# Grouped-query attention interleaved with the next chunk's projections, and probabilities turned by products over 128 rows

**Profiler page.** How to read it: one execution, slowest core, us unless ns; L and a number is a source line. 1 busy time by engine, 2 the same in 40 slices (tenths; PEclk the granted TensorE clock), 3 DMA queues, 4 the chain that set the end, 5 groups by cost and what they waited for, 6 DMA issues and landing times. The chain is left out here.

```text
span 5147.1 us, 86811 instructions
## 1 busy us (share of the span) xinstructions
PE 3979.0 (77%) x34338; PEld 3128.6 (61%) x34338; DVE 3367.1 (65%) x3447; ACT 1434.8 (28%) x2628; POOL 1246.0 (24%) x670
## 2 busy tenths in 40 slices
PE   0379888998888978766767766778978888786888
PEld 0267666776676867654444444445757767675777
DVE  8854546445564664566999999995666556665444
ACT  1432223222221004312444444441022222222000
POOL 2321323223230000001556555650002212120000
PEclk9788777887778989876999999998986677777999
DMA  0310000000020000000000000001010000002000
GB/s 24 148 66 26 19 18 17 26 26 18 15 111 18 0 0 0 9 0 37 34 34 33 34 33 34 33 0 72 0 49 2 1 2 2 1 2 78 17 17 25
DMA packets 18176, 139.61 MB, mean 27 GB/s; under 512 B 3772, under 2 KB 4424, under 8 KB 6504
## 3 DMA queue, kind: packets, MB, share of 16 engines
q1 hardware_dynamic: 17896, 135.48, 6.8%
HBM read 109.65 MB, written 24.76 MB: 26 GB/s over the span
## 5 line engine op out<-in xcount | busy, mean ns | idle before, releaser
L325 PE MATMUL banks<-arena 128*128 128x260 bf16 x4864 | 1360.9, 280 | 170.3 <-DVE arena L379 103.0
L326 PE MATMUL banks<-arena 128*128 128x260 bf16 x4864 | 1351.9, 278 | 0.0
L327 PE MATMUL banks<-arena 128*128 128x260 bf16 x4864 | 1351.1, 278 | 0.0
L1579 POOL TENSOR_TENSOR arena<-arena 128x1040 f32<-128x1040 f32 x256 | 629.3, 2458 | 1296.6 <-POOLq L1507 868.4
L1677 PE MATMUL banks<-arena 128*128 128x260 f32 x2048 | 572.1, 428 | 219.9 <-DVE arena L1612 219.1
L325 PEld LDWEIGHTS banks<-arena 128*128 128x128 bf16 x4864 | 477.0, 98 | 291.3 <-issue 156.4
L1677 PEld LDWEIGHTS banks<-arena 128*128 128x128 f32 x2048 | 408.3, 208 | 380.6 <-DVE arena L1612 314.9
L1600 DVE TENSOR_TENSOR_SCAN arena<-banks,arena 128x1040 f32<-128x1040 f32 x256 | 591.7, 2312 | 8.6 <-issue 5.3
L326 PEld LDWEIGHTS banks<-arena 128*128 128x128 bf16 x4864 | 483.8, 99 | 110.8 <-issue 0.9
L1640 ACT ACTIVATE banks<-arena 128x256 f32<-128x256 f32 x1024 | 425.8, 463 | 375.6 <-DVE arena L1600 375.6
L327 PEld LDWEIGHTS banks<-arena 128*128 128x128 bf16 x4864 | 476.0, 98 | 83.8
(11 more groups left out here) (233 smaller groups left out, 5243.9 us busy)
## 6 DMA issues: line engine op xcount, KB each, us to landing
arena<-bc_scratch SPq DMA_DIRECT2D x8, 4160.0 KB, 13.7
arena<-h_scratch SPq DMA_DIRECT2D x16, 1040.0 KB, 5.0
arena<-in_qkv_w SPq DMA_DIRECT2D x12, 1024.0 KB, 4.9
h_scratch<-arena SPq DMA_DIRECT2D x1, 8320.0 KB, 22.3
out_h<-arena SPq DMA_DIRECT2D x8, 1040.0 KB, 3.9
arena<-in_base_w SPq DMA_DIRECT2D x8, 1024.0 KB, 8.1
h_scratch<-arena SPq DMA_DIRECT2D x7, 1040.0 KB, 4.6
arena<-h_scratch SPq DMA_DIRECT2D x1, 7280.0 KB, 21.3
```

The source lines that it names most:

```text
L325: pe.matmul(out, w_of(k, 0), x_of(k, 0), start=first and k == 0, stop=False)
L326: pe.matmul(out, w_of(k, 0), x_of(k, 1), start=False, stop=False)
L327: mm = pe.matmul(out, w_of(k, 1), x_of(k, 0), start=False, stop=last and k == kts - 1)
L1579: g.tensor_tensor(st[i % ST], ux[:, m, :].unsqueeze(1).broadcast_to([P, UN, CT]), words(BC_AT + slot * BC_W + q * UW, UN, CT), ALU.mult).t ...
```

**Starting point.**

- time, median of 3 runs (lowest to highest): 5146.03 us (5141.68 to 5153.02)
- time of the profiled execution, and its span: 5148.83 us, 5147.1 us
- PE, DVE, ACT, POOL busy, of the span: 77%, 65%, 28%, 24%
- granted TensorE clock over the span: 0.844
- the turn of the probabilities, line 759, both attentions: TensorE idle before it, ended by line 695 on GpSimd: 94.0 us
- the same between 3900 and 4700 us (grouped-query layer): 0.0 us
- residual of the last group of two chunks in a row (line 1902) begins at: 4122.48 us, 4231.81 us

**Reference program.**

```python
h = h + _L0_attn_ref(_layernorm(h), qkv_w, qkv_b, out_w, out_b)   # 32 heads of 32, causal, rotary q and k
...
h = h + _L3_attn_ref(_layernorm(h), wq, bq, wk, bk, wv, bv)       # 32 query heads, 8 key/value heads
h = h + _L3_ffn_ref(_layernorm(h), ...)

def _L3_attn_ref(x, wq, bq, wk, bk, wv, bv):
    xq = (x @ wq + bq).reshape(B, S, H, D)
    xk = (x @ wk + bk).reshape(B, S, KV, D)
    xv = (x @ wv + bv).reshape(B, S, KV, D)
    q, k = _rope(xq, cos, sin), jnp.repeat(_rope(xk, cos, sin), REP, axis=2)
    v = jnp.repeat(xv, REP, axis=2)
    scores = jnp.einsum('bqhd,bkhd->bhqk', q, k) / jnp.sqrt(jnp.float32(D))
    probs = jax.nn.softmax(scores, axis=-1)
    return jnp.einsum('bhqk,bkhd->bqhd', probs, v).reshape(B, S, E)
```

**Patch.** In both softmax attentions the probabilities of 65 rows are turned by an ordinary f32 product with the identity, contracted over 128 rows whose rows 65 to 127 are zeroed once, in place of the transpose over 65 rows. In the grouped-query layer the projections of chunk c+1 are cut into pieces (a quarter of a projection tile, a rotary product, a layernorm sum, a turn of values), and a list made at build time puts the pieces between the attention steps of chunk c, in 60 slots. The first chunk's projections come before the loop; the last chunk's attention has nothing between its steps. Projections have one PSUM bank in place of four, the rotary and layernorm sums one, turned probabilities one in place of two. The rotary turn is now two products that add up in PSUM (GpSimd scales by cosine and sine before them); ScalarE takes the high part of the result and of the normalized chunk, VectorE the low parts.

```diff
+        s_all = [words((s_at, s_at + GH * S, rt_at)[i], QT, QT, S) for i in range(SB)]
...
                 for j in range(4):
-                    mm = pe.transpose(PS[0:S, 5 + u % 2, j * S:(j + 1) * S], s_buf[g % SB][:, j, u, :],
-                                      const("ident", S)[:, 0:S])
+                    mm = pe.matmul(PS[0:S, 5 + u % 2, j * S:(j + 1) * S], s_all[g % SB][:, j, u, :], ident[:, 0:S],
+                                   start=True, stop=True)
...
-                clear_rest(v, pt_all[0], pt_all[1], v_all[0], v_all[1])
+                clear_rest(v, pt_all[0], pt_all[1], v_all[0], v_all[1], s_all[0], s_all[1])
...
+        NQ7, NR7, TAIL = 12, 10, 2
+        q0_at, k0_at, vT7, raw_at = o, o + CW, words(o + CW + 2 * CT, 2, CT), o + CW + 4 * CT
+        q1_at, k1_at = STAGE_AT, STAGE_AT + CW
+        s3_at = k1_at + 2 * CT
...
+        assert o + 96 <= XS1_AT
...
+        g_ps, r_ps = PS[:, 7, 0:CT], PS[:, 0, 0:CT]
+        pt_ps, o_ps = PS[0:S, 5, 0:QT * S], PS[:, 6, 0:QT * S]
+        fill = []
+        for m in range(NQ7):
+            fill += [("gemm", m, i) for i in range(4)]
+            if 1 <= m <= NR7:
+                fill.append(("rope", m - 1, 0))
+            if m == 3:
+                fill.append(("mean", 0, 0))
+            if m == 7:
+                fill.append(("var", 0, 0))
+        fill += [("turn", 0, 0), ("turn", 1, 0)]
+        cost = dict(gemm=0.68, rope=0.9, mean=0.45, var=0.45, turn=0.85)
+        gaps = []
+        for i in range(GROUPS + TAIL):
+            tail = i >= TAIL
+            gaps += [0.75 if i < GROUPS else 0.0] + ([0.45, 0.75, 0.75, 0.75, 0.3] if tail else [0.0] * 5)
+        whole = sum(gaps) + sum(cost[x] for x, _, _ in fill)
+        sched, at, now = [], 0, 0.0
+        for j, piece in enumerate(gaps):
+            now += piece
+            here = []
+            while at < len(fill) and (now < whole * (j + 1) / len(gaps) or j == len(gaps) - 1):
+                here.append(fill[at])
+                now += cost[fill[at][0]]
+                at += 1
+            sched.append(here)
+        assert at == len(fill)
...
+        def r_free(pe, what, m, d):
+            who, k = r_before[what, m]
+            if who == "rope":
+                pe.wait_ge(QV.sem, QV.at(f"lo{k}", d))
+            elif who == "mean":
+                pe.wait_ge(LV.sem, LV.at("center", d))
+            elif who == "var":
+                pe.wait_ge(LV.sem, LV.at("n1", d))
+            elif (what, m) == ("rope", 0):
+                round_before(pe, QA, f"vt{k}", d)
+            else:
+                pe.wait_ge(QA.sem, QA.at(f"vt{k}", d))
+        def project_p(pe, d, p, what, m, i):
+            if what == "gemm":
+                w, f = (w_q, m) if m < KT else (w_k, m - KT) if m < NR7 else (w_v7, m - NR7)
+                if i == 0:
+                    if m == 0:
+                        pe.wait_ge(SX.sem, SX.prev("lo", d))
+                        round_before(pe, QA, f"ev{NQ7 - 1}", d)
+                    else:
+                        pe.wait_ge(QA.sem, QA.at(f"ev{m - 1}", d))
+                for k in (2 * i, 2 * i + 1):
+                    for w_part, x_part in ((0, 0), (0, 1), (1, 0)):
+                        mm = pe.matmul(g_ps, w[:, k, w_part, f * P:f * P + P], xs[p][:, x_part, k, :],
+                                       start=k == 0 and w_part + x_part == 0, stop=k == KT - 1 and w_part == 1)
+                if i == 3:
+                    mm.then_inc(QP.done(f"gemm{m}"), 1)
+            elif what == "rope":
+                r_free(pe, what, m, d)
+                pe.wait_ge(QG.sem, QG.at(f"sin{m}", d))
+                pe.matmul(r_ps, ident, tcos[m % 2], start=True, stop=False)
+                pe.matmul(r_ps, const("rotate"), tsin[m % 2], start=False, stop=True).then_inc(QP.done(f"rope{m}"), 1)
+            elif what == "turn":
+                r_free(pe, what, m, d)
+                pe.wait_ge(QA.sem, QA.at(f"ev{NQ7 - 1}", d))
+                for b in (2 * m, 2 * m + 1):
+                    for f in range(2):
+                        col = b % 2 * 256 + f * P
+                        mm = pe.transpose(PS[0:S, 0, col:col + P], vT7[:, f, b * S:(b + 1) * S], ident)
+                mm.then_inc(QP.done(f"turn{m}"), 1)
+            elif what == "mean":
+                LP.here = 0
+                r_free(pe, what, m, d)
+                pe.wait_ge(LV.sem, LV.at("sum", d))
+                pe.matmul(r_ps, mean_w, s1, start=True, stop=True).then_inc(LP.done("mean"), 1)
+            else:
+                r_free(pe, what, m, d)
+                pe.wait_ge(LV.sem, LV.at("sumsq", d))
+                pe.matmul(r_ps, mean_w, s2, start=True, stop=True).then_inc(LP.done("var"), 1)
+        def project_a(a, d, p, what, m, i):
+            if what == "gemm" and i == 3:
+                a.wait_ge(QP.sem, QP.at(f"gemm{m}", d))
+                if m < NR7:
+                    if m >= 2:
+                        a.wait_ge(QG.sem, QG.at(f"sin{m - 2}", d))
+                    else:
+                        round_before(a, QG, f"sin{NR7 - 2 + m}", d)
+                    dst, b = raw[m % 2], bias("q_b", m) if m < KT else bias("k_b", m - KT)
+                else:
+                    round_before(a, QP, "turn1", d)
+                    dst, b = vT7[:, m - NR7, :], bias("v_b", m - NR7)
+                a.activation(dst, g_ps, ACT.Identity, bias=b).then_inc(QA.done(f"ev{m}"), 1)
+            elif what == "rope":
+                a.wait_ge(QP.sem, QP.at(f"rope{m}", d))
+                dst = qs7[p][:, m] if m < KT else ks7[p][:, m - KT]
+                a.activation(dst[:, 0], r_ps, ACT.Copy).then_inc(QA.done(f"hi{m}"), 1)
+            elif what == "turn":
+                a.wait_ge(QP.sem, QP.at(f"turn{m}", d))
+                a.activation(v7[p][:, 2 * m:2 * m + 2, :].rearrange("p b w -> p (b w)"), PS[0:S, 0, :], ACT.Copy
+                             ).then_inc(QA.done(f"vt{m}"), 1)
+            elif what == "mean":
+                ln_a1(a, d, sq2)
+            elif what == "var":
+                ln_a2(a, d, r_ps)
+        def project_g(g, d, what, m, i):
+            if what == "gemm" and i == 3 and m < NR7:
+                g.wait_ge(QA.sem, QA.at(f"ev{m}", d))
+                if m >= 2:
+                    g.wait_ge(QP.sem, QP.at(f"rope{m - 2}", d))
+                else:
+                    round_before(g, QP, f"rope{NR7 - 2 + m}", d)
+                for x, dst in (("cos", tcos), ("sin", tsin)):
+                    g.tensor_tensor(dst[m % 2].rearrange("p (b s) -> p b s", b=CB),
+                                    raw[m % 2].rearrange("p (b s) -> p b s", b=CB),
+                                    const(f"{x}_q" if m < KT else f"{x}_k").unsqueeze(1).broadcast_to([P, CB, S]), ALU.mult
+                                    ).then_inc(QG.done(f"{x}{m}"), 1)
+        def project_v(v, d, p, nxt, what, m, i):
+            if what == "rope":
+                v.wait_ge(QA.sem, QA.at(f"hi{m}", d))
+                dst = qs7[p][:, m] if m < KT else ks7[p][:, m - KT]
+                v.tensor_tensor(dst[:, 1], r_ps, dst[:, 0], ALU.subtract).then_inc(QV.done(f"lo{m}"), 1)
+            elif what == "mean":
+                ln_v2(v, d, nxt, r_ps)
+            elif what == "var":
+                ln_v4(v, d, r_ps)
+                ln_v5(v, d)
+        def split_a7(a, d, p):
+            a.wait_ge(LV.sem, LV.at("out", d))
+            a.activation(xs[1 - p][:, 0], xn, ACT.Copy).then_inc(QH.done("hi"), 1)
+        def split_v7(v, d, p):
+            v.wait_ge(QH.sem, QH.at("hi", d))
+            v.tensor_tensor(xs[1 - p][:, 1], xn, xs[1 - p][:, 0], ALU.subtract).then_inc(SX.done("lo"), 1)
...
+                def attend(c, slot, nxt):
                     V.here = 0
-                    n = c
-                    c1 = following(v, c)
-                    ln_v1(v, n, h_chunk(c1))
-                    for m in range(NR7):
-                        rope_v(v, c, m)
-                        if m == 3:
-                            ln_v2(v, n, h_chunk(c1))
-                        if m == 6:
-                            ln_v3(v, n, sq)
-                    for g in range(GROUPS + LAG + 1):
-                        if 0 < g <= GROUPS:
-                            soft_sum(v, c, g - 1)
-                        if g > LAG:
-                            done = g - LAG - 1
-                            b, half = done // 2, done % 2
-                            dst = h_chunk(c)[:, half * 4:half * 4 + 4, b * S:(b + 1) * S]
-                            v.wait_ge(PE.sem, PE.at(f"O{done}", c))
-                            v.tensor_tensor(dst, PS[:, 7, 0:4 * S].rearrange("p (j t) -> p j t", j=4), dst, ALU.add
-                                            ).then_inc(V.done(f"ctx{done}"), 1)
-                        if g < GROUPS:
-                            soft_top(v, c, g, False)
-                        if g == 2:
-                            ln_v4(v, n)
-                        if g == 3:
```

(209 more changed lines are left out.)

61 lines of the change are left out of this document (59 added, 2 removed).

**Effect.** New time over old: 1.0052, so slower.

| | before | after |
|---|---|---|
| time, median (lowest to highest) | 5149.66 us (5141.68 to 5154.57, 6 runs) | 5173.22 us (5164.12 to 5184.40, 6 runs) |
| ratio, with its 95% interval | | 1.0052 (1.0041 to 1.0063) |
| profiled execution, span | 5148.83 us, 5147.1 us | 5184.40 us, 5182.6 us |
| granted TensorE clock over the span | 0.844 | 0.895 |

The change made the kernel 0.5% slower. The profiled execution of after is the longest of its six, 11 us above the median, so differences between the two traces run some 10 us too high in total.

What follows compares the result with a forecast made beforehand. TensorE was taken to bound the grouped-query layer's chunk of 109.3 us. Savings of 107 us there and 25 us in the first attention gave a forecast of 5015 us, range 4900 to 5100 us.

Steps and rivals of the forecast that it cites:

- 107 in the grouped-query layer: Grouped-query layer: seven steady chunks save 15 us each by filling TensorE's waits with the next chunk's projections, 107 us.
- the dearer turns: First attention: turning probabilities by product costs 4 x 0.2 us more in each of 64 groups, 51 us at full clock.
- the interleaving lifts the clock: Grouped-query layer: TensorE filled with the next chunk's projections stays dense and near the full clock.
- The price of the work in a chunk, 87 us: Steady grouped-query chunk: projections 37 us, ten more rotary products about 6, eight attention groups 44, together 87 us.
- "About 7" us a chunk: Grouped-query chunk: single PSUM banks and longer operations ahead of ScalarE's copies add about 7 us to 87, making 94.
- First projections alone and last attention alone for the price of one chunk: Grouped-query layer's ends: first projections and last attention, not interleaved, together cost what one chunk did before.
- A gain of 25 us in the first attention: First attention: turns get dearer, but TensorE idles 94.0 us for GpSimd and may get more clock; 25 us gained, uncertain.

**Why the prediction was wrong.**

The forecast was 5015 us, a gain of 131 us: 107 in the grouped-query layer and 25 in the first attention. Measured was 5173.22 us, a loss of 0.5%. By the two traces, whose difference runs some 10 us high, the forecast missed 92 us in the grouped-query layer (15.0 us gained), 49 us in the first attention (24.4 us lost) and 28 us in the last layer.

The main cause is in two parts, each shown by a run. First, the gain was mostly not there: the grouped-query layer fell only from 885.5 to 870.5 us, because TensorE waited in the interleaved chunks for a copy that stood behind the layernorm's square on ScalarE. With the square moved back the kernel took 5119.66 us, about 55 us less. Second, a loss as large as the one measured came from a layer that the change does not touch: the last layer grew from 482.9 to 510.7 us because its TensorE loop lay at another place in the instruction stream. With 32 instructions ahead of that loop, in idle time, the changed kernel took 5147.05 us, level with before (ratio 1.0007); with 232 ahead of the same loop the kernel before took 5163.37 us (ratio 1.0047).

A further 40 us were left lying in the grouped-query layer: with transposes in that layer alone the kernel took 5129.70 us. This is no miss of the sum, which had the dearer turns in it; what the forecast did not ask is whether the interleaving needs them, and it does not.

Point by point:

- **That the interleaving lifts the clock** was right: 0.73 to 0.93 over the layer. It is the interleaving that does it: with transposes over 65 rows in it the clock was still 0.91. The sum took the full clock, which is a little too high.
- **The price of the work in a chunk, 87 us,** was about right: a turn as a product takes 0.62 us where 0.6 was forecast, and TensorE is busy 89.10 us in a chunk whose longest wait is gone.
- **"About 7" us a chunk for single banks and for the longer operations ahead of the copies on ScalarE** is the step that failed most: the term was mis-sized. A chunk of 94 us was forecast, 102.8 was measured, 62 us over seven chunks; the overhead on the 87 us was 15.8 us and not 7. The mechanism was named and its size was off: one wait alone, the copy behind a 1.94 us square that itself waits for VectorE, was 6.34 us, and a chunk was 7.3 us longer by it, the clock being lower too (0.95 against 0.98). With that wait gone the chunk took 95.5 us.
- **The loop was not in the sum.** Two of the seven interleaved chunks begin with the jump back to the loop's start and take 112 us where their neighbours take 102.8, 19 us in all. Both gaps at its start are put down to issue, with no releaser; from the timeline of PE of the kernel after:

```profile
4087.44 0.39 PE L2215 MATMUL banks<-arena 32*65 32x65 bf16 x18 [4.36 <-issue]
4090.78 0.73 PE L2215 MATMUL banks<-arena 32*65 32x65 bf16 x30 [2.94 <-issue]
```

  No run took the loop away. That these 9 us are instruction fetch is not shown; it is read from the same double gap as in the last layer, and from the 4 packets that the instruction queue moved from 4082 to 4095 us, where later in the chunk it moved about one in 10 us.
- **First projections alone and last attention alone for the price of one chunk** was nearly right, 8 us too low: up to the first interleaved chunk's end 178.5 us, less 102.8 for that chunk, plus 57.6 for the last attention, is 133.3 us; the first chunk before, with the start of the layer, took 125.0.
- **A gain of 25 us in the first attention** was wrong, and on the wrong side. The forecast let the dearer turns hide in the 94.0 us that TensorE idles for GpSimd ahead of them, or be paid by the clock. The wait stayed, at 98.6 us: the turns come behind it and lengthen what follows. The turns grew from 163.0 to 228.1 us busy; the higher clock (0.86 against 0.80) gave back 16 us at the value products and some 28 at the others, so that TensorE's busy time grew by 21 us. With the transposes put back there the kernel took 5152.29 us, about 18 us less.
- **The last layer was taken as unchanged.** The profile of before could not show it: there the loop is fetched once (7 packets of the instruction queue) and no jump back shows a gap above 0.3 us put down to issue.

The four losses undone one at a time (the wait behind the square, the products in the grouped-query layer, the place of the last layer's loop, the products in the first attention) are worth about 55, 40, 23 and 18 us; together they would be 136 us, and the kernel would then be near 5037 us, 22 above the forecast. That they add up was not tried, and 40 of them are a saving that the forecast did not count on.

**What to carry to other kernels.**

When work of two chunks is interleaved, the order on the helper engines counts as much as that on TensorE: a long operation that waits for a third engine, queued ahead of a short copy that TensorE needs, stops TensorE for nearly its whole wait (here 6.34 us in a chunk), and the lower clock adds to it. If interleaving already keeps TensorE dense, a form of an operation that costs more only to look denser is pure loss (here 40 us); price each change alone. And when a layer with identical instructions changes its time, look at the idle time put down to issue at its loop's start and at the instruction queue's packets before looking for a cause in the data or the clock.

**What the runs showed of the hardware.**

- The last layer, with the same TensorE loop, ran in 477 to 485 us or in 503 to 512 us by the loop's place alone. Three cases appeared: fetched once (7 packets of the instruction queue, about 16 KB each by 0.11 MB over 7; 482.5 and 484.7 us); fetched in every round with one gap of 1.6 to 2.0 us at the jump back (35 packets, 477.0 us); fetched in every round with a second gap of 3.1 to 4.3 us ten products later (34 or 35 packets, five traces). In the changed kernel the gaps at three jumps sum to 16.6 of the 27.8 us that the layer lost. The rest goes with the clock: behind the jumps products came 0.22 us apart in place of 0.11 (the 1.2 GHz level), and over the layer it was 0.91 in place of 0.94.
- The Trainium skill, "Runtime: NRT & Kernel Launch", section "Instruction fetch mechanics", says that TensorE holds 128 KiB of instructions, refilled in 16 KiB blocks of 256 instructions, that crossing a block is mostly hidden, and that a taken branch whose target lies outside the current window of two pages stalls until the target is fetched. The packet size agrees with the runs here, and so does the stall where the loop was fetched in every round. The window of two pages does not fit the two traces with 7 packets: a round has about 830 product records and as many weight loads, far more than two blocks, and the jump back over them moved no packet and showed no gap.
- What the second gap is stays open. That it is the end of a block shortly after the jump, and so a crossing that is not hidden, fits the shifts (232 instructions in the kernel before brought it to the same product as in the changed kernel, 120 did not), but no trace names the block.
- Fetching in every round cost nothing that can be told from the noise where the second gap was absent: 35 packets, three gaps of 5.3 us in all, 477.0 us for the layer, and a ratio of 1.0004 (0.9988 to 1.0020) for the kernel.
